# Constant half-precision products on TensorE at the start and the end of each image's attention

### What does this kernel compute?

```python
x = x + _L0_conv_ref(_ln_c(x), ...)          # the change acts in here
# in _L0_conv_ref
qkv = x @ qkv_w.T + qkv_b
...
attn = jnp.einsum('bnhwd,bnhwkd->bnhwk', q, k_win) * SCALE
attn = attn + bias[None, :, None, None, :]
attn = jax.nn.softmax(attn, axis=-1)
out = jnp.einsum('bnhwk,bnhwkd->bnhwd', attn, v_win)
...
return out @ proj_w.T + proj_b
```

### What was edited?

`idle_work(count)` issues `count` products of a constant 128 x 128 half-precision block with 512 constant columns, into bank 7; nobody reads the result, and the next real product that uses the bank starts it afresh. The calls stand after the last query/key/value product of an image (4), among the scores of its tiles 0 and 1 (2, 3, 3 and 3), and after each projection but the first (2 each). `filler` moves up from the recurrence, unchanged.

```diff
+            filler = spread_w[:, :, :].rearrange("p u c -> p (u c)").bitcast(F16)
+
+            def idle_work(count):
+
+                for _ in range(count):
+                    pe.matmul(bank[7][:, :], filler[:, 0:C], filler[:, 0:512], start=True, stop=True, skip_group_check=True)
+
...
                         pe.matmul(bank[2 * n + c % 2][:, 0:CH], WT[:, w, :], N[:, ds(b * T + c * CH, CH)],
                                   start=True, stop=True).then_inc(qkv_mm, 1)
+                idle_work(4)
                 pe.wait_ge(qv_kept, 14 * b + 14)
                 pe.wait_ge(k_kept, 7 * b + 7)
...
-                scores(0, range(HEADS))
+                scores(0, range(3))
+                idle_work(2)
+                scores(0, range(3, HEADS))
                 turn_values(0)
-                scores(1, range(HEADS))
+                idle_work(3)
+                scores(1, range(2))
+                idle_work(3)
+                scores(1, range(2, HEADS))
+                idle_work(3)
                 for t in range(TILES):
                     turn_probs(t)
...
                     pe.matmul(bank[4 + c % 2][:, 0:CH], WT[:, WP_, :], N[:, ds(b * T + c * CH, CH)],
                               start=True, stop=True).then_inc(proj_mm, 1)
+                    if c:
+                        idle_work(2)
```

More of the change, by code:

```diff
@@ L852, in turn @@
                     mm.then_inc(res_turned, 1)
-            filler = spread_w[:, :, :].rearrange("p u c -> p (u c)").bitcast(F16)
             def steps(n, s, first, last):
```

### What does the profiler show before the change?

The page is one execution under the profiler, slowest core; times in us unless marked ns, Lnnn a source line. Parts: engine busy times, 40 slices in busy tenths (PEclk is TensorE's granted clock), DMA queues, the critical chain, the costliest instruction groups (busy, mean ns, idle before and its releaser), DMA issues.

```text
span 3909.6 us, 162904 instructions
## 1 busy us (share of the span) xinstructions
PE 3436.6 (88%) x68921; PEld 1876.6 (48%) x68921; DVE 1487.1 (38%) x3296; ACT 1575.6 (40%) x5664; POOL 608.3 (16%) x670
## 2 busy tenths in 40 slices
PE   6999998998699999978767988988898889888988
PEld 3454555544388888878423333333333333333333
DVE  5564656578477777768894000000000000000000
ACT  3364645552266666642214323332333233333332
POOL 1010100114644444433020000000000000000000
PEclk8786969799799999988989999999999999999999
DMA  5000000003522222235000000000000000000000
GB/s 95 4 2 18 17 3 19 2 32 129 155 45 41 43 39 45 39 87 155 0 0 1 5 6 8 6 8 6 8 8 6 8 6 8 6 8 6 8 6 10
DMA packets 186206, 107.42 MB, mean 27 GB/s; under 512 B 121969, under 2 KB 173621, under 8 KB 183295
## 3 DMA queue, kind: packets, MB, share of 16 engines
q1 hardware_dynamic: 182760, 85.94, 9.3%
q0 software_dynamic: 2896, 13.64, 1.0%
HBM read 56.67 MB, written 42.14 MB: 25 GB/s over the span
## 4 chain that ended last, share of the span: by engine, by line
PE 30%; ACT 13%; issue 7%; DVE 3%; DVEq 0%; POOL 0%; ACTq 0%; POOLq 0%
PE bank L862 22%; ACT WORK L1068 13%; PE bank L866 2%; PE bank L570 1%; PE bank L840 1%; PE bank L850 1%; DVE sums L1393 1%; DVE N L1135 1%; PE bank L585 1%; PE bank L832 0%; PE bank L576 0%; DVE sums L1392 0%; PE bank L802 0%; DVE X L1409 0%; ACT A L1057 0%
## 5 line engine op out<-in xcount | busy, mean ns | idle before, releaser
L866 PE MATMUL bank<-spread_w 128*32 128x512 f16 x12544 | 1260.4, 383 | 0.0
L1068 ACT ACTIVATE WORK<-bank 128x4 f32<-128x4 f32 x3136 | 545.0, 174 | 1240.1 <-PE bank L862 1240.1
L862 PEld LDWEIGHTS bank<-WORK,WT 128*32 128x32 f32 x25088 | 498.0, 109 | 1129.5 <-ACT WORK L1068 1052.7
L862 PE MATMUL bank<-WORK,WT 128*32 128x4 f32 x25088 | 773.5, 184 | 210.4 <-issue 48.3
L1439 DVE COPY WORK<-bank 112x512 f32<-112x512 f32 x28 | 19.4, 692 | 1755.3 <-PE bank L850 1755.3
L1339 DVE COPY G<-bank 128x512 f32<-128x512 f32 x784 | 495.8, 684 | 162.9 <-PE bank L747 98.4
L1016 ACT COPY G<-bank 128x512 f32<-128x512 f32 x784 | 418.7, 594 | 230.0 <-PE bank L747 148.1
L769 PE MATMUL bank<-G,E 128*32 128x128 f32 x12544 | 406.9, 276 | 3.2 <-issue 3.2
L866 PEld LDWEIGHTS bank<-spread_w 128*32 128x32 f16 x12544 | 376.5, 100 | 0.0
L769 PEld LDWEIGHTS bank<-G,E 128*32 128x32 f32 x12544 | 327.9, 110 | 24.5 <-issue 4.6
L535 POOL TENSOR_TENSOR WORK<-X,WORK 128x448 f32<-128x448 f32 x28 | 37.9, 1354 | 1859.0 <-ACT WORK L1068 1859.0
(11 more groups left out here) (207 smaller groups left out, 3573.4 us busy)
## 6 DMA issues: line engine op xcount, KB each, us to landing
u_freq_d<-u_f POOLq DMA_DIRECT2D x16, 784.0 KB, 4.6
u_in<-u_freq_d SPq DMA_DIRECT2D x49, 256.0 KB, 2.9
y_freq_d<-y_out SPq DMA_DIRECT2D x196, 64.0 KB, 1.6
y_in<-y_freq_d SPq DMA_DIRECT2D x16, 784.0 KB
A<-in_x_dram SPq DMA_DIRECT2D x4, 1568.0 KB, 21.1
x_parked_d<-X SPq DMA_DIRECT2D x4, 1568.0 KB, 5.8
X<-x_parked_d SPq DMA_DIRECT2D x4, 1568.0 KB, 10.6
out_dram<-WORK SPq DMA_DIRECT2D x28, 224.0 KB, 2.4
```

Of the source, the lines that this page charges most:

```text
L862: mm = pe.matmul(bank[s][o:o + C // 4, B * t:B * t + B], WT[:, WV_R, o:o + C // 4], prev, start=False, stop=True, skip_group_check=True)
L866: pe.matmul(bank[6][o:o + C // 4, :], filler[:, o:o + C // 4], filler[:, 0:512], start=True, stop=True, skip_group_check=True)
L1068: act.activation(ys[:, s, B * t:B * t + B], bank[s][:, B * t:B * t + B], ACT.Sigmoid).then_inc(y_ready, 1)
```

### What were the times without the change?

| | |
|---|---|
| time, median of 3 | 3932.62 us (3920.49 to 3934.04) |
| profiled execution: time / span | 3911.42 us / 3909.6 us |
| TensorE (PE) busy | 3436.6 us, 88% of the span |
| VectorE (DVE), ScalarE (ACT) busy | 1487.1 us (38%), 1575.6 us (40%) |
| mean granted TensorE clock | 0.927 |
| attention, from the first scores of image 1 to the last projection of image 4 | 140.4 to 842.0 us of the span |

### Did it help?

New time over old: 0.9746, so faster.

| | before | after |
|---|---|---|
| time, median of 4 | 3930.35 us (3920.49 to 3934.04) | 3819.4 us (3816.41 to 3819.95) |
| ratio after / before | | 0.9746, 95% interval 0.9703 to 0.9788 |
| profiled execution, span | 3909.6 us | 3818.1 us |
| mean granted clock of the span | 0.927 | 0.958 |

The kernel is 2.5% faster by this ratio, 2.8% by the two medians.

A forecast was written before the change was run, and what follows sets the result against it. The prediction took TensorE to set the pace in the four images' attention whenever its clock is low. Sum: 3932.6 - 90 (gain) + 12 (cost), about 3855 us, 8 times in 10 between 3830 and 3920.

The forecast's parts named there:

- What half clock costs: Attention of four images: half-clock time is worth 39% of itself, at most 103 us of 266 us.
- forecast gain: Clock held through the start of each image's attention: 85 to 95 us gained, 90 in the sum.
- later falls: Short clock falls later in an image stay, so of at most 103 us the gain was taken as 85 to 95.
- Which gaps: Before each image's tiles: waits for VectorE's score products (eight of 0.5 us) and last projection evictions, thin products between.
- The rival: Clock falls on thin score products anyway, new products push back scores VectorE awaits: about 3955 us; slower given 0.11.
- The cost: 15 products at each image's start, 12 among its last projections: 10 to 15 us paid, the rest in waited time.
- the forecast's ceiling: New products in four images: 27 x 0.383 x 4 = 41 us, from 383 ns a product into a quarter array.
- The base: Whole kernel before the change taken as 3932.6 us, the start of the sum.

### Why was the prediction right about the clock and low on the gain?

**The main cause.** TensorE's clock no longer falls to half at the start of the four images. The kernel before spent 249 us of its trace in four falls there (68.3, 58.0, 71.7 and 51.2 us); after the change there is none, and the four images take 550.2 us in place of 640.7, 90.5 us less, where the whole spans differ by 91.5 us. It was shown from both sides: with the products at the images' start kept and those among the projections dropped, the kernel took 3822 us; with only those among the projections, 3883 us and a fall in every image; and with the start left as before but 16 of the products in one block behind the first scores, the clock fell, came back within 6.8 us, and the kernel took 3842 us.

**What half clock costs: right.** It was forecast that half-clock time is worth 39% of itself, from four tiles that took 29.18 us at one level and 17.91 at the other. In the images half-clock time went from 266 us to 14 (four short falls of 3.4 us). The net 90.5 us and the 7.1 us that the products cost inside the images (the point on the cost below) make 97.6 us for 252.6 us of half clock: 0.386. The forecast gain of 85 to 95 us was a little low, as it left more of the later falls standing than stayed.

**Which gaps: right in kind.** It was forecast that the fall comes from TensorE's waits, with thin products between, among an image's first scores, and not from the scores alone. With only the 11 products among the scores the kernel took 3826 us without a fall at a start; with only the 4 ahead of them it took 3856 us and fell in every image. The rival, a fall that comes all the same and a time of 3955 us (given without its sum), is out. Not shown is that the waits are what matters: the 11 products fill them, but they also put work on the whole array (128 rows by 128 columns) between thin products of 32 by 112, and no run does one without the other. The wait ahead of the first scores is for VectorE's last copy of the value product, not for the projections that end an image. No wait in that place is longer than 0.85 us. In image 1 of the kernel before TensorE was busy for 3.45 of the 5.01 us from the first scores to the first transposes, and the clock fell; in the other three images it fell 1.7 to 1.9 us after the first scores, behind waits of 0.85 and 0.54 us. The Trainium skill, "TensorE: Matmul & The Clock Gate", section "A second HAM failure mode: psum-queue depth-cycling", tells of another kernel whose frequent brief idling between groups of products made the clock alternate between its two levels; this trace agrees in kind, with waits of 0.41 to 0.85 us and the fall at 145.2 us.

**The cost: a step that failed.** For the 27 products an image, 10 to 15 us in all were to be paid, 12 in the sum. Measured at full clock, the start of an image grew from 5.01 to 5.77 us and the projections from 6.67 to 7.69 us, 4 x (0.76 + 1.02) = 7.1 us. But the forecast took the projections' products for pure cost, and the turn to the next image gave 1.7 to 2.1 us back three times, 5.8 us: the short fall in the wait there went, and the query, key and value products took 16.05 us in place of 17.65. That this comes from the projections' products is shown: without them, the start's kept, the turns took 21.2 to 21.6 us; with them alone, 19.1 to 19.5. So 1.3 us were paid net, not 12. The products took less than the forecast's ceiling of 383 ns as well: four of them are one block of 1.03 us.

**The base: the step that failed most.** The gain was read from one profiled execution of 3911 us and taken from a median of 3933 us, 21 us above it. The kernel before differs from one execution to the next by how long its clock is low: 19 executions beside the experiments took 3852 to 3929 us, the two ends with a mean clock of 0.947 and 0.922. In half-clock time these are 2 x 0.053 x 3849.9 = 408 and 2 x 0.078 x 3927.5 = 613 us, and the 77.6 us between the two spans are 0.38 of the difference. A straight line through all 19 rises by 0.39 us for each us at half clock, and none lies more than 5.5 us off it: the clock explains nearly the whole spread. Where in the kernel the difference lies is shown by two of its traces, which differ by 39.2 us in the four images and by 38.7 us in all. With products among the first scores that spread is gone (3816 to 3827 us in all 12 executions of the three kernels that have them). So what the change takes away depends on the execution it is compared with: 91.5 us between the first two traces, 111 us between the medians of the first round, 87 us where the start's products were run alone in another. The time came out at 3819.4 us, 35.6 us under the forecast and 10.6 under the low end of the range; the base (21 us), the smaller cost (11 us) and the larger gain (8 us gross) each push that way. Behind the last image, where nothing was changed, the trace after was 6.4 us longer; by the clock records it had 283 us at half clock there against 264, worth some 7 us at 0.39 (an estimate).

**Left open.** What ends a fall among the tiles: the same tiles, with TensorE busy throughout, stayed at half clock for 13.7 us in one image and 71.7 in another, and short falls later in an image ended among the same tiles after 3.4 us. With the block of constant products behind the first scores the fall was over after 6.8 us in each of the four images; the tiles worked without a wait as well, so the want of waits alone does not end a fall, but what in the block did no run tells apart. The Trainium skill, "TensorE: Matmul & The Clock Gate", section "What's actually happening", has it that the low clock is the default and activity releases it; the block of products agrees with that, while the tiles' own work, with TensorE busy by the records for 71.2 of 71.7 us, was slow to bring the release.

### What carries over to other kernels?

Look at the granted clock by stage before anything else: a stage in which TensorE is busy throughout at 0.50 is not at its limit (here four tiles took 29.18 us at 0.50 and 17.91 us at 1.00), so look at the few microseconds before the fall. Here the fall came behind two to four waits of 0.4 to 0.9 us between small products, and 11 constant products among those, in all of the waits but the first, into a bank whose contents nobody reads at that point, brought the median from 3909 to 3826 us for under 1 us an image. Take several executions of the kernel before: where its time wanders with the clock, one trace doesn't tell what holding the clock is worth.

### What did the runs show that was not expected?

- A fall that costs so much sits on so little: in image 1 the clock fell after 5 us in which TensorE was busy for 69% of the time, in the others still sooner, and in two traces it then stayed low for 13.7 to 71.7 us with TensorE busy for 97 to 100% of them.
- The kernel before has no single time: 3852 to 3934 us over all its executions, and in the 19 beside the experiments the time at half clock explains it to within 5.5 us. After the change four executions lie within 3.6 us.
- The products among the projections, with the clock already high, cost nothing: they slow the projections by 1.02 us an image and give 1.7 to 2.1 us back at each of the three turns to the next image.
- Filling only the gap ahead of an image's first scores, with 4 products, does not hold the clock, but in its one trace the falls came out shorter (23.9 and three times 10.2 us). Why is not known.
